# A DeltaNet and mixture-of-experts layer on one core: loop body rotated, state masks, deviations and query factors moved from GpSimd to ScalarE, last expert written by token

**Trace summary.** One profiled execution on the slowest core, in us unless ns is written; L12 is line 12 of the kernel. 1 busy time (PEld: TensorE's weight loads), 2 busy tenths in 40 slices (PEclk: granted clock), 3 DMA queues, 4 the chain that ended last, 5 costly groups with the idle time before them and its releaser, 6 DMA issues.

```text
span 358.6 us, 10885 instructions
## 1 busy us (share of the span) xinstructions
PE 256.2 (71%) x4566; PEld 201.0 (56%) x4566; DVE 196.5 (55%) x730; ACT 113.3 (32%) x233; POOL 143.7 (40%) x152
## 2 busy tenths in 40 slices
PE   3886796876796977695786576520799999999600
PEld 2554556665555765464764455410488888888600
DVE  5487385776737756838648656561144443433326
ACT  3278223722323531523351210120123333333100
POOL 1055232522483414374414176046044444455532
PEclk9999678686576568569558555555599999999965
DMA  6992000000010000010000010001322334421064
GB/s 208 306 393 94 4 3 4 3 4 2 18 47 2 4 2 4 10 54 2 4 2 5 1 48 19 3 22 44 105 83 79 98 122 120 132 87 34 20 224 132
DMA packets 17154, 22.81 MB, mean 64 GB/s; under 512 B 2535, under 2 KB 11128, under 8 KB 17106
## 3 DMA queue, kind: packets, MB, share of 16 engines
q1 hardware_dynamic: 14770, 17.89, 15.5%
q0 software_dynamic: 2336, 4.24, 3.6%
HBM read 11.54 MB, written 11.10 MB: 63 GB/s over the span
## 4 chain that ended last, share of the span: by engine, by line
PE 44%; DVE 19%; issue 15%; ACT 9%; DMA 6%; POOL 3%; SPq 1%; POOLq 0%; DVEq 0%
PE ps L1694 9%; PE ps L1711 7%; PE ps L1384 6%; PE ps L1409 5%; PE ps L1480 3%; DVE arena L979 3%; PE ps L1513 2%; DMA X<-in_x 2%; PE ps L1568 2%; DVE arena L1040 2%; DMA arena<-pair_out 2%; PE ps L1401 2%; ACT arena L812 2%; DVE last_p L1326 1%; PE ps L1423 1%
## 5 line engine op out<-in xcount | busy, mean ns | idle before, releaser
L712 POOL DMA_INDIRECT pair_out<-arena,meta x40 | 39.0, 975 | 51.8 <-DVE arena L1317 37.1
L928 ACT ACTIVATE arena<-ps 128x385 f32<-128x385 f32 (+1 forms) x64 | 27.7, 439 | 67.7 <-PE ps L1694 66.9
L1711 PE MATMUL ps<-w2t,arena 128*128 128x128 f32 x320 | 42.8, 281 | 1.3 <-DVE arena L1317 1.3
L1711 PEld LDWEIGHTS ps<-w2t,arena 128*128 128x128 f32 x320 | 40.0, 191 | 3.8 <-DVE arena L1317 2.8
L608 POOL DMA_INDIRECT dispatched<-row,idx x32 | 31.6, 988 | 23.9 <-issue 12.5
L1694 PE MATMUL ps<-arena,w1t 128*128 128x256 f32 (+1 forms) x128 | 40.0, 458 | 1.1 <-issue 1.1
L1480 PE MATMUL ps<-v,wts 32*32 32x9 f32 x2048 | 27.3, 186 | 11.2 <-issue 11.2
L1384 PE MATMUL ps<-const,arena 128*128 128x128 f32 x120 | 25.2, 360 | 14.2 <-DMA arena<-dispatched 11.7
L1480 PEld LDWEIGHTS ps<-v,wts 32*32 32x32 f32 x2048 | 24.9, 127 | 14.6 <-issue 13.6
L1694 PEld LDWEIGHTS ps<-arena,w1t 128*128 128x128 f32 x128 | 24.4, 201 | 11.9 <-issue 3.6
L654 POOL TENSOR_TENSOR arena<-arena,const 128x576 f32<-128x576 f32 x16 | 20.9, 1310 | 24.0 <-DVE arena L1040 23.9
(11 more groups left out here) (181 smaller groups left out, 484.5 us busy)
## 6 DMA issues: line engine op xcount, KB each, us to landing
dispatched<-fill SPq DMA_DIRECT2D x12, 260.0 KB, 4.7
arena<-dispatched SPq DMA_DIRECT2D x8, 325.0 KB, 2.9
w1t<-in_w SPq DMA_DIRECT2D x8, 256.0 KB, 2.6
w2t<-in_w SPq DMA_DIRECT2D x8, 256.0 KB, 2.9
pair_out<-zero SPq DMA_DIRECT2D x4, 512.0 KB, 6.3
arena<-pair_out SPq DMA_DIRECT2D x4, 512.0 KB, 5.3
out<-arena SPq DMA_DIRECT2D x4, 256.0 KB, 2.5
const<-in_constants SPq DMA_DIRECT2D x1, 774.0 KB, 7.3
```

The lines of the kernel that those rows point to most:

```text
L712: pool.indirect_dma_start(pair_d, bass.IndirectOffsetOnAxis(ap=meta[:, u, a, 0:1].bitcast(U32), axis=0), orow[:, u, a, :], None, bounds_ch ...
L928: a_.activation(hid[:, u, f, c0:c0 + cn], ps[:, k % 4, 0:cn], ACT.Silu).then_inc(hid_done[u].sem, 1)
L1711: m = mm(row_bank(u, a)[:, 0:P], hid[:, u, f, 1 + a * P:1 + (a + 1) * P], w2t[:, u, f, :], start=(f == 0), stop=(f == FT - 1))
```

**Timings so far.**

| | us |
|---|---|
| median of 3 executions (356.5 to 362.18) | 357.81 |
| the profiled execution, own time | 360.37 |
| its span, first to last instruction | 358.6 |
| TensorE busy in the span | 256.2 (71%) |
| VectorE | 196.5 (55%) |
| GpSimd | 143.7 (40%) |
| ScalarE | 113.3 (32%) |

**Computes.**

```python
h = layernorm(x) * (1 + ca) + sa
x = x + ga * attn(h)                       # ga, gb: per sequence and channel
h = layernorm(x) * (1 + cb) + sb
x = x + gb * ffn(h)

def attn(x):       # 16 heads of 8 channels, 2 decay rates per head
    q, k, v = x @ Wq, x @ Wk, x @ Wv       # rope on q and k, then phi = elu + 1
    beta = clip(sigmoid(x @ Wbeta + bbeta), 0.001, 0.999)
    # per token: M = M*beta + k v^T ; Z = Z*beta + k ; y = (q M) / (q Z + eps)
    h = x + y @ Wo + bo
    return ln_gamma * layernorm(h) + ln_beta

def ffn(x):        # 8 experts, top 2 by softmax, 641 slots per expert
    rank = running count of the tokens that chose the same expert
    out = w2[e](silu(w1[e](x)))            # 128 -> 512 -> 128
    return sum over the two choices of prob * out + x
```

**Change tried.**

- **The bodies are rotated.** `normalised`, `norm_T`, the decay logits and the first projection tile of group m = g+2 stand at the end of body g, among `second_T`, `route` and `ranks` of group g; the next body begins with the other three projection tiles and `exponents`. For this the decay logits get columns of their own (`Z_ps`), routing uses the top half of bank 7, `v1`, `vx` and `dec` are doubled, and `row` and `idx` have a copy per group.
- **GpSimd** keeps in the loop the decayed keys, x plus its bias and the dispatch. The dispatch of group g-1 stands at the start of body g; that of group 2 waits for the last attention tile.
- **ScalarE** gets `mask_states` (8 instructions of 32 partitions by 8x9 elements a tile, where GpSimd had one of 128x576), the deviations as Ln and Exp, and the query factors as 4 Exp with a bias that masks. Its value copies (`values`, `block_values`) are split between the start and the middle of the body.
- **VectorE** makes all four rope products, in halves of two tiles, and the four `residual` steps at the end of the last body.
- **Ranks**: three more small matmuls replace the count tile by tile; a count of the whole group follows off the way (`counted`).
- **Attention**: the value half comes before the query half.
- **Last expert**: its rows carry the gate already and go to a second part of `pair_out`, indexed by token. The pairs are loaded when expert 6's rows are out, and the token rows (4 pieces of 256 KB) behind expert 7's; one addition per group is left after them. Two indirect DMAs instead of one carry the 641st slots.

```diff
         def whole(g):
-            return Part(g, g, 0, TG, (T6, T7, T4, T4, T5))
+            return Part(g, g, 0, TG, (T6, T7, T4, T7_top, T4))
...
-            for u in range(2):
-                sp.wait_ge(osc[u].sem, osc[u].now(NE // 2 - 1))
-            sp.wait_ge(s_lastS, 16)
+            sp.wait_ge(osc[0].sem, osc[0].now(NE // 2 - 1) + 16)
             for g in range(GROUPS):
                 sp.dma_start(yb[:, g].rearrange("p t k c -> p (t k c)"), pair_v[g]).then_inc(s_yb[g], 16)
+            sp.wait_ge(osc[1].sem, osc[1].now(NE // 2 - 1))
+            sp.wait_ge(s_lastS, 16)
+            for g in OUT_ORDER:
+                sp.dma_start(yt[:, g].rearrange("p t c -> p (t c)"), token_v[g]).then_inc(s_yt[g], 16)
...
+            pool.wait_ge(s_const, 16)
+            keys_decayed(0)
+            for g in range(GROUPS - 1):
+                if g:
+                    dispatch(whole(g - 1), 0, TG)
+                else:
+                    residual_bias(0)
+
+                pool.wait_ge(u_ps.sem, u_ps.now(g))
+                keys_decayed(g + 1)
+                residual_bias(g + 1)
+
+            pool.wait_ge(att_ps.sem, att_ps.now(GROUPS - 1))
+            dispatch(whole(GROUPS - 2), 0, TG)
+            dispatch(half_a, half_a.lo, half_a.hi)
+            dispatch(half_b, half_b.lo, half_b.hi)
...
+            def inv_std(p, n):
+
+                at = slice(p.lo, p.hi)
+                act.wait_ge(stats_b.sem, stats_b.now(p.g, p.stats + (n + 1) * (2 * p.n + 1)))
+                a_.activation(log_ve[:, 0, at], ve[:, 0, at], ACT.Ln).then_inc(log_done.sem, 1)
+                act.wait_ge(log_done.sem, log_done.now(p.step, n + 1))
+                a_.activation(rstd[:, 0, at], log_ve[:, 0, at], ACT.Exp, scale=-0.5).then_inc(rstd_done.sem, 1)
...
+                for i in range(NSUB):
+                    f = a_.activation(fq[:, :, i], T4[:, 0:TG * HC], ACT.Exp, bias=K["qbias"][:, i:i + 1], scale=-1.0)
+                f.then_inc(fq_done.sem, 1)
...
+                for c in range(HALF // HP):
+                    r = slice(c * 32, (c + 1) * 32)
+                    for h in range(HP):
+                        at = (c * HP + h) * E1
+                        f = a_.mul(sbd[r, t % 2, :, :, at:at + E1].rearrange("p j a w -> p (j a) w"),
+                                   state[r, BPT * t:BPT * (t + 1), :, h * E1:(h + 1) * E1].rearrange("p j a w -> p (j a) w"),
+                                   K["odd"][r, h:h + 1])
+                f.then_inc(sbd_done.sem, 1)
...
+                for n, (m_, r, name) in enumerate(((m1, 0, "cos"), (m2, 1, "sin"), (m3, 0, "sin"), (m4, 1, "cos"))):
+                    v_.tensor_tensor(m_[:, lo:hi], uv[:, :, :, r, :], rope_table(name, g, lo, hi), ALU.mult).then_inc(rope_a.sem, hi - lo)
+                    if n == 0 and hi == TG:
+                        block_rates(g)
```

More of the change, by code:

```diff
@@ L915, in _ @@
             copy_scores(0, 1)
+            mask_states(0, 0)
+            input_inv_std(2, 2, 3)
+            mask_states(0, 1)
+            input_inv_std(3, 3, GROUPS + 1)
+            normalised(1)
+            act.wait_ge(s_bo, 16)
+            kept_input(0)
+            layer_input(1)
+            softplus(1)
             for g in range(GROUPS - 1):
@@ L1228, in dve_body @@
                     weights(half_b)
-                    residual(half_a)
-                    residual(half_b)
+                    for gr in range(GROUPS):
+                        residual(gr)
             statistics(0)
-            shifts(1, 1, 2)
             dve.wait_ge(s_c, 16)
@@ L1488, in adds @@
                     pe.wait_ge(st_done.sem, st_done.now(g, 2 * t * BPT))
+                    if t == 2 and g:
+                        pe.wait_ge(slot_steps.sem, slot_steps.before(g, 1))
                 else:
@@ new lines, in ranks @@
+                if p.step:
+                    pe.wait_ge(count_done.sem, count_done.now(p.step - 1))
+                at = lambda t: p.T_l[:, 64 + t * NE:64 + p.hi * NE]
+                mm(at(p.lo), tri_b[:], msk[:, p.lo:p.hi].rearrange("p t e -> p (t e)"), start=True, stop=False, skip_group_check=True)
+                for t in range(p.lo, p.hi - 1):
+                    mm(at(t + 1).rearrange("p (t e) -> p t e", e=NE), ones_b[:],
+                       msk[:, t:t + 1, :].to_broadcast([P, p.hi - t - 1, NE]), start=False, stop=False, skip_group_check=True)
@@ L1592, in pe_body @@
+                adds(g, 2)
+                scores(g, 2)
                 attention(g, 1)
-                tile_ahead(g, 3)
+                adds(g, 3)
+                scores(g, 3)
                 if more:
-                    exponents(n)
-                if more:
+                    query_T(n)
                     attention(g, 2)
-                    query_T(n)
+                    key_T(n)
                     attention(g, 3)
-                    key_T(n)
                     input_back(whole(g))
```

610 lines of the change are left out of this document (325 added, 285 removed).

**Estimate beforehand.** Waits between engines were taken to set the loop period, TensorE being nearest to filling it. Start +1.5, two periods -16, after the last period -3.5 and end -6 sum to -24: 357.8 to 334 us, range 320 to 348.

**Outcome.** Change in run time: -4.0%.

The kernel after takes 342.75 us (median of 4 runs, 342.43 to 343.97), the kernel before 357.47 in the same set: ratio 0.960 (0.957 to 0.964). The prediction said 334 with a range of 320 to 348: faster, as said, by 15 us where it said 24. In a later set, on another chip, the same kernel took 343.45 (ratio 0.957, 0.950 to 0.964). Medians here are of all executions of a kernel; ratios and their intervals leave out executions more than 1.5% above that kernel's fastest.

The account below looks back on a forecast made before the run.

Parts of the forecast that it names:

- The head: From the second input's transposes to the next group's first decay logit matmul: 6.0 us instead of 12.95, so -6.9 a period.
- The period of 48 us: Loop period between second transposes: terms sum to -8.1, from 56.2 us to about 48; two whole periods give -16.
- The state masks: Masks moved to ScalarE as 8 instructions, 2.3 us a tile, four per period in its queue: +5.3 us a period.
- Stalls at the port gone: VectorE rope and choice operations no longer held by GpSimd operations, from projections to the next period: -4.6 us a period.
- The port with the dispatch: Rope products on VectorE beside GpSimd's indirect DMAs may wait for the DMA in flight: +1.0 us a period, between 0 and 6.
- The rival of the port: Rope waits for the dispatch, 6 us a period instead of 1, in two bodies: total 344 us; chance 0.14.
- The clock rival: TensorE stays at 2.4 GHz in projections and transposes, each period gives 3 to 4 us more: total 327; chance 0.14.
- ScalarE is the chain: Every loop step passes through ScalarE's one queue, a period is worth only -1 to -2: total 351; chance 0.08.
- Slower by the masks' price: Short ScalarE mask instructions cost 0.67 us each, 5.4 us a mask, 13 on the path: total 374; chance 0.04.
- The start: Stretch before the first period, up to the first second-input transposes: +1.5 us, between -3 and +4.
- After the last period: Last body, VectorE's chain counts: a stall, a residual, tile count and GpSimd masks leave; -3.5 us, between -5 and 0.
- The end: After the last row writes: smaller loads and one addition left, last addition at 348.3 to 350.5 against 355.6; -6 (-4.5 to -7.3).

Follow-up runs that it names:

- e10: Kernel after with TensorE's ranks of group g put back ahead of the next layer input's transposes, decay logits and first projection tile: 348.28 us.
- e3: Kernel after with every ScalarE state mask instruction issued twice, the first time into a tile nobody reads: 368.14 us.
- e9: Kernel before with GpSimd's two rope products done by VectorE instead, nothing else changed: 357.20 us, ratio 1.000.
- e2: Kernel after with the state masks put back on GpSimd as one product of 128x576 per tile: 338.17 us.
- e5: Kernel after with VectorE's four residual products and additions moved from the end of the last body into the expert stage: 342.12 us.
- e1: Kernel after with each tile's eight ScalarE state mask instructions replaced by one VectorE product of 128x576: 341.78 us.
- e7: Kernel after with the mask of (0,1) and the last input deviation moved behind group 1's input on ScalarE, the deviation before it moved earlier: 340.46 us.
- e4: Kernel after with ScalarE's copy of the last group's first-half transposed output ahead of the mask of (3,3): 341.31 us.
- e6: Kernel after with the residual steps in the expert stage and group 2's dispatch no longer waiting for the last attention tile: 341.90 us.
- e8: Kernel after with all sixteen operations of the last stage on VectorE, none on GpSimd: 339.95 us.

**Why the prediction was right, and where it was not.**

*The head (-6.9).* Right: 5.64 and 5.65 us for the 6.0 forecast. e10 gives 2.7 us of it back, and the period pays some eight tenths of them.

*The period of 48 us.* Right as a number (48.1 and 47.9), and partly by luck, for its parts do not add up as the prediction added them. The step that failed is the addition itself, as if a period were one chain. The state masks were entered with +5.3: their duration was right (2.45 us a tile for 2.3), and so was the slope of 2.5 to 3 us per 0.1 us (2.6 in e3), but taking them off ScalarE gives back 0.7 to 0.9 us. With +0.8 for +5.3 the prediction's sum would be -12.6 and its period 43.6; 48 was measured, so the gains among its terms are too large together by about 4.4 us. Which of them is not settled. Of the head's 6.9 us e10 tested 2.7. The value copies (-3.4) and the early projection tile (-1.0) were not. "Stalls at the port gone" (-4.6, and +0.7 for the rope products that VectorE gets in exchange) was tested in part only: e9 wins nothing that can be told, but VectorE won 1.0 and 2.7 us a period there and not 3.9. Or none of them was too large by itself, and the chains that e2 shows behind the masks swallow the rest. A sentence beside the sum had said so: "TensorE's 42 to 43 us fit into it barely, so it becomes nearly the bound". In none of the twelve profiles with the rotated loop is the mean of the two periods below 46.7, whatever was taken away.

*The port with the dispatch (+1.0, bounds 0 and 6).* It is 0 for VectorE: the sixteen rope products of the two periods take 0.42 us each, with the dispatch beside them in both. The prediction read L979's row as evidence that a DMA holds a two-input product. The row could not tell: only 0.51 us of that DMA were left when L979 began (104.41 to 104.92), and the product takes 0.68, so the mask caught it. e9 separates the two, since L970 and L971 ran through indirect DMAs unharmed. The Trainium skill (SBUF — State Buffer, "Who interferes with whom") infers that generating DMA descriptors does not collide with such a product. For VectorE the trace agrees with this; for GpSimd it does not everywhere, since its DMAs took 1.35 to 1.41 us beside `residual` and 0.97 without it (e5). The rival of the port and its 344 fall with the 0.42 us, though the total came out near there for other reasons.

*The clock rival.* Not in the kernel after: 0.65 and 0.64. Its price of 3 to 4 us a period was too high as well: e2's period at 0.79 is 0.8 us shorter than its period at 0.64, e1's at 0.76 is 2.6 shorter. *ScalarE is the chain:* not at 2.45 us a mask, but e3 shows it begins right above. *Slower by the masks' price:* eight instructions of 32 partitions take 0.30 us from start to start, far from the 0.67 of L812.

*The start (+1.5, found +2.9).* Inside its range. ScalarE's two masks and the two deviations stand before `normalised(1)`; the "against about 2 us won" was too much. The masks alone are not it (0.3 us in e1, 0.8 in e2), because the last deviation waits for VectorE's statistics of the later groups; e7 wins 2.8 us by moving this deviation and one mask.

*After the last period (-3.5, found +0.4).* The largest miss, and outside its bounds of -5 to 0. Two costs were not in the sum. The mask of (3,3) stands ahead of the first half's copy (1.5 us by e4), which the prediction had priced in the loop and not here; here GpSimd had done it beside other work. And VectorE's `residual`, which the change puts behind the last weights, stretches the last four DMAs (1.0 us by e5). The prediction had "the last half's weights are ready 16 us after it" as the reason why the DMAs hide, and counted the 0.69 of `residual` as gone from VectorE's chain; it moved beside the dispatch of these weights. Its 15.4 us for sixteen DMAs also leave out the 0.30 us between them: at the 1.28 us from start to start that the prediction itself names they are 20.5, longer than the 16 us in which they should hide. e6 shows that this cost 0.5 us at most. The rest of the 3.9 us was not separated.

*The end (-6, found -4.2).* The last addition ends 7.1 us after the row writes land (330.7 to 337.8), inside the forecast's 5.4 to 7.6 and 5.6 less than before; e8 wins 0.9 of it by taking GpSimd's products away. The forecast let the outputs behind it take as long as before, and there 1.4 us are lost: the four pieces leave within 2.34 us, and the span ends 4.4 us after the last addition (337.8 to 342.2), where it was 3.0. Its bound of -4.5 does not follow from its own figures, which give -5.1.

*The experts (0, found +0.9).* Over fourteen profiles with nearly the same stage it is 92.5 to 94.2; nothing is to be explained.

**What to carry to other kernels.**

Before adding up the edits of a loop, set the busy time of its busiest engine beside the new sum. Where the sum comes near it, or near the next chain of waits, further gains no longer add while losses do (here 0.8 us for a mask term of 5.3 that was taken away, 6.5 of 8 for one that was doubled), so bounds belong at that floor and not round every term; an experiment that doubles one cost tells only one side of the knee, one that removes it tells the other. Before an experiment is read as "this stall is worth nothing", see in its trace how much of the stall went. And when work changes its engine, go once through every queue it enters, the last iteration's too: there the order differs, and that is where the largest part of this forecast was lost.

**What the runs showed of the hardware.**

A two-input VectorE product of 0.7 us is held by a GpSimd tensor operation until this ends (4.42, 2.22, 1.94 us), but not by its indirect DMA. An instruction of the second normalisation, a tensor with two scalars a row (L1119 in e2), was held too, 1.27 instead of 0.34 us. The indirect DMA itself took 1.35 to 1.41 instead of 0.97 us beside `residual`, and four of the sixteen in the two periods of the kernel after took 1.17 to 1.46; beside the products of 0.7 us in e9 it stayed at 0.97. Which VectorE operations lengthen it was not tested.

GpSimd starts a row of indirect DMAs 0.97 to 1.07 us behind the end of the VectorE instruction that releases it (145.42 to 146.39, 227.72 to 228.69 and 97.33 to 98.40 in the kernel after).

The granted clock is not a property of the kernel: with the same instructions TensorE's busy time in a period was 42 us at 0.64 and 37.5 at 0.76 to 0.79, in the two periods of one execution (e1, e2). At the higher clock the period was only 0.8 (e2) to 2.6 us (e1) shorter.

TensorE stands still for 1 to 2 us inside runs of attention matmuls that wait for nothing in the program, in both kernels: in the kernel after the chain of waits has

```profile
192.11 1.69 PE ps L1559 x125
193.81 1.74 issue
```

At the same place e1 has 1.83 us. What causes it was not tested; it is part of why a period does not come near 42 us.
